# Row sums of two tiles moved by one matmul, and the even tile's residual one step later

## The diff under test

One matmul of eight columns in the odd step moves the sums of both tiles of a pair, and one reduction and one reciprocal serve both. The last two tiles keep a move each. The even tile's residual moves from the middle of the odd step to its end, its statistics to the next (even) step, and its Newton steps and output rows on GpSimd to that even step too, ahead of those of the odd tile. ScalarE waits, before the exponential of an even tile, until the pair before has been moved.

```diff
+            def move_pair(i):
+                pe.wait_ge(p_ready, SC * (2 * i + 2))
+                need(pe, sum_found, i)
+                pe.matmul(t_bank[1][:, 0:2 * SC], to_tile[:, :], row_sum_of[:, :, :],
+                          start=True, stop=True).then_inc(sum_moved, 1)
...
@@ TensorE, step @@
                 score(*ahead, 3)
-                move_sums(t, slot)
+                if slot:
+                    move_pair(i)
                 attend(i, slot, 0, chunks=2)
...
@@ ScalarE, step @@
+                if slot == 0:
+                    act.wait_ge(sum_moved, pairs)
                 exp(t, slot, 0)
...
@@ VectorE @@
+            def invert_pair(i):
+                dve.wait_ge(sum_moved, i + 1)
+                dve.tensor_reduce(row_sum[:, :], t_bank[1][:, 0:2 * SC].rearrange("p (s c) -> p s c", c=SC), AX_X,
+                                  ALU.add).then_inc(sum_found, 1)
+                dve.wait_ge(sum_found, i + 1)
+                dve.reciprocal(inv_sum[:, :, 0], row_sum[:, :]).then_inc(sum_inverted, 1)
...
@@ VectorE, step @@
                 transpose_p(t, 0)
+                if slot == 0:
+                    residual_stats(i - 1, 0)
                 pT_lo(t, 0)
                 transpose_p(t, 1)
-                residual(*behind)
-                residual_stats(*behind)
+                if slot == 0:
+                    residual(*behind)
+                    residual_stats(*behind)
                 pT_lo(t, 1)
                 add_adj(*ahead, 2)
                 add_adj(*ahead, 3)
                 whole_max(t + 1, 1 - slot)
-                invert_sum(t, slot)
+                if slot:
+                    invert_pair(i)
                 transpose_p(t, 2)
+                if slot:
+                    residual(*behind)
...
@@ GpSimd @@
-            def turn(t, i, slot, again):
-                pT_lo(t, 0)
-                pT_lo(t, 1)
-                newton(TILES + 2 * i + slot, slot)
-                pT_lo(t, 2)
-                finish(i, slot, again)
-                pT_lo(t, 3)
+            def turn_even(i, again):
+                pT_lo(2 * i, 0)
+                pT_lo(2 * i, 1)
+                newton(TILES + 2 * i - 2, 0)
+                finish(i - 1, 0, again)
+                pT_lo(2 * i, 2)
+                pT_lo(2 * i, 3)
+                newton(TILES + 2 * i - 1, 1)
+                finish(i - 1, 1, again)
+
+            def turn_odd(t):
+                for c in range(SC):
+                    pT_lo(t, c)
...
@@ GpSimd, after the loop @@
             pT_lo(TILES - 2, 0)
+            newton(2 * TILES - 4, 0)
+            finish(TILES // 2 - 2, 0, True)
             pT_lo(TILES - 2, 1)
```

More of the change, by code:

```diff
@@ L146, in two_layers @@
     row_sum_of = little("row_sum_of", [P, 2, SC])
-    row_sum = little("row_sum", [P, 1])
+    row_sum = little("row_sum", [P, 2])
     inv_sum = little("inv_sum", [P, 2, 1])
@@ L571, in score, with move_last @@
                     done.then_inc(s_product, 1)
-            def move_sums(t, slot):
-                pe.wait_ge(p_ready, SC * (t + 1))
-                need(pe, sum_found, t - 1)
+            def move_pair(i):
[3 more added lines that the diff above has]
+                          start=True, stop=True).then_inc(sum_moved, 1)
+            def move_last(slot):
+                pe.wait_ge(p_ready, SC * (TILES - 1 + slot))
+                pe.wait_ge(sum_found, TILES // 2 - 1)
                 pe.matmul(t_bank[slot][:, 0:SC], to_tile[:, :], row_sum_of[:, slot, :],
@@ L623, in first_step @@
                 attend(0, 0, 0)
-                move_sums(0, 0)
                 attend(0, 0, 1)
@@ L635, in last_steps @@
                 attend(i, 0, 0)
-                move_sums(2 * i, 0)
+                move_last(0)
                 for c in range(1, SC):
@@ L639, in last_steps @@
                 attend(i, 1, 0)
-                move_sums(2 * i + 1, 1)
+                move_last(1)
                 for c in range(1, SC):
@@ L758, in pT_hi_part, with step @@
                                ACT.Copy).then_inc(pT_hi, 1)
-            def step(t, slot):
+            def step(t, slot, pairs=0):
+                if slot == 0:
+                    act.wait_ge(sum_moved, pairs)
                 exp(t, slot, 0)
@@ L780, in _ @@
             with act.Fori(1, TILES // 2 - 1) as i:
-                step(2 * i, 0)
+                step(2 * i, 0, i)
                 step(2 * i + 1, 1)
@@ L795, in deal_half @@
                                   scores[:, 1, c * SCW + a * AW:c * SCW + (a + 1) * AW]).then_inc(p_dealt[c], 16)
+            act.wait_ge(sum_moved, TILES // 2 - 1)
             exp(TILES - 2, 0, 0)
@@ L1009, in pT_lo, with invert_last, residual @@
                         pT_split[:, (PP * c + 1) % 4, HI]).then_inc(pT_lo_dve, 1)
[L1011 to L1017, removed]
+            def invert_pair(i):
[4 more added lines that the diff above has]
+                dve.reciprocal(inv_sum[:, :, 0], row_sum[:, :]).then_inc(sum_inverted, 1)
+            def invert_last(slot):
+                dve.wait_ge(sum_moved, TILES // 2 + slot)
+                dve.tensor_reduce(row_sum[:, 0:1], t_bank[slot][:, 0:SC], AX_X, ALU.add).then_inc(sum_found, 1)
+                dve.wait_ge(sum_found, TILES // 2 + slot)
+                dve.reciprocal(inv_sum[:, slot, :], row_sum[:, 0:1]).then_inc(sum_inverted, 1)
+            def residual(i, slot, last=False):
                 t = 2 * i + slot
-                dve.wait_ge(sum_inverted, t + 1)
+                dve.wait_ge(sum_inverted, i + slot + 1 if last else i + 1)
                 dve.wait_ge(ln_done, TILES + t - 1)
@@ L1071, in first_step @@
                 transpose_p(0, 2)
-                invert_sum(0, 0)
             def step_before_last(i):
@@ L1092, in step_before_last @@
                 transpose_p(t, 3, turned_at_end[t, 3], after=2)
-                invert_sum(t, 0)
+                invert_last(0)
                 pT_lo(t, 2, turned_at_end[t, 2])
@@ L1110, in last_step @@
                 turn(2)
-                residual(i, 0)
+                residual(i, 0, last=True)
                 residual_stats(i, 0)
@@ L1115, in last_step @@
                 lo(2)
-                invert_sum(t, 1)
+                invert_last(1)
                 newton_here(t - 1, 0, 0)
@@ L1159, in _ @@
             last_step(TILES // 2 - 1)
-            residual(TILES // 2 - 1, 1)
+            residual(TILES // 2 - 1, 1, last=True)
             residual_stats(TILES // 2 - 1, 1)
@@ L1251, in pT_lo @@
                                    pT_split[:, PP * c % 4, HI].bitcast(F32), ALU.subtract).then_inc(pT_lo_pool, 1)
-            def turn(t, i, slot, again):
-                pT_lo(t, 0)
-                pT_lo(t, 1)
-                newton(TILES + 2 * i + slot, slot)
-                pT_lo(t, 2)
-                finish(i, slot, again)
-                pT_lo(t, 3)
[L1261 to L1265, removed]
+            def turn_even(i, again):
[10 more added lines that the diff above has]
+                    pT_lo(t, c)
+            turn_odd(0)
+            turn_odd(1)
+            turn_even(1, False)
+            turn_odd(3)
             with pool.Fori(2, TILES // 2 - 1) as i:
-                turn(2 * i, i - 1, 1, True)
-                turn(2 * i + 1, i, 0, True)
+                turn_even(i, True)
+                turn_odd(2 * i + 1)
             pT_lo(TILES - 2, 0)
+            newton(2 * TILES - 4, 0)
+            finish(TILES // 2 - 2, 0, True)
             pT_lo(TILES - 2, 1)
```

## The program it belongs to

```python
x = _layernorm(x + relu((adj @ x) @ W.T + b))
q = x @ Wq.T + bq
k = x @ Wk.T + bk
v = x @ Wv.T + bv
a = q @ k.T * (1 / sqrt(256)) + adj + adj
x = _layernorm(x + softmax(a, axis=-1) @ v)
```

## Where the time went without the edit

| What | Value |
|---|---|
| median of 3 runs | 1168.4 us (1168.27 to 1170.28) |
| the profiled execution: time, span | 1168.73 us, 1167.0 us |
| TensorE busy: matmuls, weight loads | 1153.8 us (99%), 999.3 us (86%) |
| VectorE, ScalarE, GpSimd busy | 847.5 us (73%), 479.8 us (41%), 604.5 us (52%) |
| mean granted TensorE clock | 0.999 |
| matmul records of the moves of sums | 64, median 212 ns, from 468.9 to 1149.4 us |

### Its profile

How to read it: one execution, slowest core, us unless ns; L and a number is a source line. 1 busy time by engine, 2 the same in 40 slices (tenths; PEclk the granted TensorE clock), 3 DMA queues, 4 the chain that set the end, 5 groups by cost and what they waited for, 6 DMA issues and landing times. The chain is left out here.

```text
span 1167.0 us, 23011 instructions
## 1 busy us (share of the span) xinstructions
PE 1153.8 (99%) x6276; PEld 999.3 (86%) x6276; DVE 847.5 (73%) x1649; ACT 479.8 (41%) x725; POOL 604.5 (52%) x1072
## 2 busy tenths in 40 slices
PE   9999999999999999999999999999999999999996
PEld 8888888888888898888888888888888888888885
DVE  7665665665656586778787787877877778778786
ACT  7434343343343353354443344344344344334343
POOL 0287777777777740354443444444444444445334
PEclk9999999999999999999999999999999999999999
DMA  7666666666665588988888989888878778878874
GB/s 259 220 223 231 216 221 237 214 226 225 218 231 185 190 254 227 220 215 227 209 218 216 200 212 217 207 217 218 206 212 217 210 209 219 208 206 221 208 199 75
DMA packets 152953, 249.28 MB, mean 214 GB/s; under 512 B 16544, under 2 KB 111520, under 8 KB 152928
## 3 DMA queue, kind: packets, MB, share of 16 engines
q1 hardware_dynamic: 147840, 236.12, 73.0%
q0 software_dynamic: 4512, 12.33, 3.3%
q10 hardware_dynamic: 576, 0.52, 0.3%
HBM read 160.83 MB, written 20.97 MB: 156 GB/s over the span
## 5 line engine op out<-in xcount | busy, mean ns | idle before, releaser
L1250 POOL TENSOR_TENSOR pT_split<-pT,pT_split 128x512 fp32r<-128x512 f32 x125 | 162.4, 1300 | 336.8 <-ACT pT_split L757 336.1
L481 PE MATMUL o_bank<-rhs_split,a_split 128*128 128x512 f32 x1024 | 321.7, 395 | 0.0
L589 PE MATMUL o_bank<-rhs_split,pT_split 128*128 128x512 f32 x1024 | 247.0, 392 | 0.0
L757 ACT ACTIVATE pT_split<-pT 128x512 fp32r<-128x512 f32 x250 | 144.2, 624 | 247.6 <-DVE pT L1000 163.4
L837 DVE TENSOR_TENSOR pT_split<-pT,pT_split 128x512 fp32r<-128x512 f32 x125 | 158.0, 1264 | 111.7 <-ACT pT_split L757 108.9
L484 PEld LDWEIGHTS o_bank<-rhs_split,a_split 128*128 128x128 f32 x1024 | 192.4, 188 | 45.5
L687 ACT ACTIVATE a_split<-a_raw 128x1024 fp32r<-128x1024 f32 x128 | 135.5, 1061 | 210.7 <-DMA a_raw<-in_adjT 161.0
L589 PEld LDWEIGHTS o_bank<-rhs_split,pT_split 128*128 128x128 f32 x1024 | 189.5, 188 | 37.8
L750 ACT ACTIVATE scores<-scores,exp_bias 128x1024 f32<-128x1024 f32 x128 | 145.9, 1141 | 165.1 <-DVE exp_bias L993 165.1
L484 PE MATMUL o_bank<-rhs_split,a_split 128*128 128x256 f32 x1024 | 201.2, 278 | 0.0
L414 PE MATMUL s_pair<-x1T_split,z_tile 128*128 128x512 f32 x512 | 200.0, 391 | 0.0
(11 more groups left out here) (113 smaller groups left out, 1078.8 us busy)
## 6 DMA issues: line engine op xcount, KB each, us to landing
a_raw<-in_adjT SPq DMA_DIRECT2D x128, 512.0 KB, 5.8
dealt<-scores SPq DMA_DIRECT2D x508, 128.0 KB, 3.4
adj_ring<-in_adj SPq DMA_DIRECT2D x126, 512.0 KB, 4.8
z_scratch<-z_stage SPq DMA_DIRECT2D x32, 256.0 KB, 3.5
z_tile<-z_scratch SPq DMA_DIRECT2D x32, 256.0 KB, 4.2
x_raw<-in_xT SPq DMA_DIRECT2D x8, 512.0 KB, 4.1
resid<-in_x SPq DMA_DIRECT2D x32, 128.0 KB, 2.2
x_scratch<-normed POOLq DMA_DIRECT2D x32, 128.0 KB, 2.1
```

The source lines that it names most:

```text
L481: pe.matmul(o_bank[slot][:, :], a_split[:, slot, c, HI, cols], rhs_split[:, jt, :, :], start=(jt == 0), stop=False)
L589: pe.matmul(o_bank[slot][:, :], pT_split[:, piece % 4, HI, k, :], rhs_split[:, piece * GT + k, :, :], start=(piece == 0 and k == 0), stop= ...
L1250: pool.tensor_tensor(pT_split[:, PP * c % 4, LO], turned[:, 0:GT], pT_split[:, PP * c % 4, HI].bitcast(F32), ALU.subtract).then_inc(pT_lo_ ...
```

## Forecast, written ahead of the run

TensorE, 99% busy in the attention steps, was taken to set the time; 15 moves saved at 0.25 us give 3.7 us, all on it, with no stall expected. Forecast 1164.9 us, between 1163.9 and 1167.4; chance of faster 0.73.

## On the chip

Change in run time: +0.38%.

With the change the kernel took 1172.84 us (median of 11 runs, 1171.06 to 1178.84), against 1168.27 us (11 runs, 1167.17 to 1170.74) before. The ratio is 1.0038, with a 95% interval of 1.0029 to 1.0048: slower by about 0.4%, where 1164.9 us was forecast. The profiled execution of the kernel after took 1172.51 us, with a span of 1170.8 us and a mean granted clock of 0.997 (before: 0.999).

What follows compares the result with a forecast made beforehand.

Steps and rivals of the forecast that it cites:

- A move of sums costs TensorE 0.25 us, and 15 fewer give 3.7 us: On TensorE in attend: a move costs 4.10 against 3.85 us; 15 saved give 3.7 us, eight columns adding a few nanoseconds each.
- The even tile's residual and its statistics fit in VectorE's idle time: On VectorE: the residual (0.93 us) fits where it idled 1.30 us, the statistics (about 1.4 us) where it idled 2.60 us.
- Some 7 us of GpSimd's work meet an idle stretch of 5 us: GpSimd's even step: odd tile's first low part 2 us late, transpose 1.5 us; TensorE needs them 3 us later, no stall.
- The last two tiles may give back a few tenths: At the loop's end, where GpSimd finishes tile 28 between two low parts: a few tenths of a us may be lost.
- The strongest way to the other side: GpSimd's lump reaches TensorE: 0.5 us in each of 15 pairs, 7.5 lost against 3.7 won, 1172.2 us; chance of slower 0.09.

## Afterwards

### Why the prediction was wrong

The main cause of the slowdown is the order of GpSimd's work. The change gives GpSimd both tiles' Newton steps and output rows in the even step, ahead of the odd tile's first low part. VectorE's next transpose has to wait for that low part, and its wait for GpSimd rose from 2.2 us in all to 53.8 us, in 15 waits. Two runs show its weight. With GpSimd's odd tile put back in a step of its own, and all else of the change kept, the kernel took 1164.65 us, which is 0.9964 of the kernel before in its own round, where the change was at 1.0038 (1172.84 us). With GpSimd's new order alone put in the kernel before, that took 1179.5 us instead of 1169.54 us.

Point by point:

- *A move of sums costs TensorE 0.25 us, and 15 fewer give 3.7 us.* Right. With the pair's move and with a move for each tile in the same order of work, the kernel took 1164.65 and 1168.38 us: 3.73 us for 15 moves, 0.25 us each. In their traces a pair of tiles takes 44.27 and 44.52 us. Eight columns cost as much as four: 4.10 us from the last score matmul to the low pass in both.
- *The even tile's residual and its statistics fit in VectorE's idle time.* Right. The 1.30 us of idle time fell to 0.41 us and the 2.60 us vanished, and that order with a move for each tile ran at 0.9991 of the kernel before, which is no difference.
- *Some 7 us of GpSimd's work meet an idle stretch of 5 us, so the odd tile's first low part comes 2 us late and the transpose behind it 1.5 us late; TensorE needs the pieces 3 us later, so it does not stop.* This is the step that failed, and its size was wrong, not its path. Measured against the start of the product that uses them, the low part came 4.6 us later than before and the transpose 4.0 us later (0.2 us ahead of the product instead of 4.2 us). Of the 4.6 us, 2.2 us are GpSimd's work less the idle stretch, as estimated; the other 2.4 us are that the low part in front of that work was itself late. ScalarE then began the two high parts 1.2 us after the product instead of 2.85 us ahead of it, and TensorE stopped: 0.19 us of its weight loads in the odd step looked at and 0.58 us in the even step behind it. The estimate put the new work into a step in which all other engines kept their old times. But a late transpose makes the next step's low parts late too, and with them the start of GpSimd's chains; the lateness came round and grew over the first pairs of the loop until TensorE waited. The first two pairs of the loop took 44.27 us each, with the forecast saving and no loss, and the later ones up to 44.85 us, against 44.52 us before.
- *The last two tiles may give back a few tenths.* Too small: they cost 3.78 us. The reason given, that GpSimd finishes tile 28 between two low parts, was wrong as well: that work is still there with GpSimd's odd tile put back, and the last tiles then take 47.18 us against 47.15 us before. VectorE left the loop 3.5 us late. ScalarE makes tile 30's second high parts only after the exponential of tile 31, which came 4.2 us late, and that reached TensorE as one wait of 3.24 us.
- *The strongest way to the other side is that GpSimd's work reaches TensorE at 0.5 us a pair, ending at 1172.2 us.* This is what happened in kind. That its time comes so near the measured 1172.84 us is luck: the loss was 4.1 us over the 14 pairs of the loop that the traces bound (0.29 us a pair) and 3.8 us in the last tiles, so 7.9 us against 3.7 us won, and nearly half of it stood where that rival did not look. Its chance of 0.09 was put too low.

The Trainium skill, "Perfetto Trace Analysis", Optimization Strategy, says to find the gaps on the engine that is optimized and to follow each back through what it waited for. That is the reading above, from TensorE over ScalarE and VectorE to GpSimd, and the trace agrees with it. The Trainium skill, "Perfetto Trace Analysis", Identifying the Most-Contended Engine, finds the bottleneck by occupancy, and takes GpSimd's occupancy also as a fair measure of how close it is to its roofline. Here GpSimd was busy 51% of the span, less than the 52% before, far from both, and still set the wait. The order of its work counted, not the amount.

### What to carry to other kernels

An instruction that is taken off the bounding engine is worth what two like stretches with and without it differ by (0.25 us here, met by the runs), but only while every engine that feeds the bounding one keeps its lead. When small work is moved between steps on a helper engine, read how far ahead of its use each product stands, and let the delay run through several rounds of the loop; a slack taken from one round with the neighbours at their old times is too kind (here 1.5 us of lateness became 4.0 us). Spread two chains over two steps rather than stack them in front of the next tile's first piece, and look at the end of the loop by itself, where a lead that was used up in the loop comes due at once.

### What the runs showed of the hardware

The two slow kernels have the shortest records on VectorE. Its 125 low parts took 1131 ns each with GpSimd's new order alone (1179.5 us), 1222 ns with the change (1172.84 us) and 1264 ns before (1168.27 us). With GpSimd's odd tile put back they took 1344 ns, whether the pair's move was there (1164.65 us) or not (1168.38 us). One subtraction of the same shape takes 0.69 us when GpSimd has only its single-element Newton steps, and 1.37 us beside a GpSimd subtraction; in the timeline after:

```profile
782.68 1.22 POOL L1217 TENSOR_SCALAR normed<-acc,mean_var,rstd 128x256 f32<-128x256 f32 x1 [0.22 <-POOL rstd L1210]
...
795.13 0.71 DVE L847 TENSOR_TENSOR pT_split<-pT,pT_split 128x512 fp32r<-128x512 f32 x1 [1.30 <-ACT pT_split L764]
...
823.46 0.69 DVE L847 TENSOR_TENSOR pT_split<-pT,pT_split 128x512 fp32r<-128x512 f32 x1
```

The slower one began at 818.56, while a subtraction on GpSimd ran from 818.09 to 819.38, and ended at 819.93. The Trainium skill, "SBUF — State Buffer", SBUF: two separate sides, says that VectorE with two operands in SBUF and GpSimd reading SBUF share a pair of ports, and that the second of the two waits for the whole of the first. For GpSimd's subtractions the trace agrees to 0.14 us: VectorE ended 0.55 us after GpSimd's, against 0.69 us for one by itself, and so it did, to 0.01 us, in all 93 low parts of the kernel after that began while GpSimd made one, though they took 1.35 to 1.81 us. The wait can also fall on GpSimd: its scaling of the output rows took 1.22 us at 782.68, where no subtraction of VectorE met it, and 1.73 us at 795.04, where the one at 795.13 ran inside it and took 0.71 us. The starts in the trace do not tell which of the two waits, since there GpSimd's stands first. So the busy time of VectorE's low parts here counts waits for GpSimd's subtractions, and less of it is no sign of a faster kernel.
